# Cross-attention and a routed feed-forward layer: blocks of experts beside attention, and gate and up as three fp32r products

## What was changed

Blocks start at slot 20 instead of 30, so that twelve slots hold a group of attention and a pair of blocks, and there are 60 slots instead of 70. The table is made in seven steps, one after each tile from the second on; a step names the next eight blocks, the last all that are left. The experts' gate and up weights are loaded one expert per slot, and the later tiles of x one per tile. GpSimd centres an expert's weights, ScalarE rounds them to fp32r (wgu_hi), and GpSimd takes the rest (wgu_lo). The transposed rows are split in the same way, by ScalarE and VectorE. Gate and up becomes three fp32r products into one bank, low by high, high by low and high by high. The tile y_in now lies in the memory of a_sb.

```diff
-    EARLY_TILES = 5
-    EARLY = (2 * TOK * EARLY_TILES - E * (P - 1)) // P // 2 * 2
-    F0 = G - 2
+    STEPS = {t: (8 * (t - 1), 8 * t) for t in range(1, NT - 1)}
+    STEPS[NT - 1] = (8 * (NT - 2), BLOCKS)
+    F0 = 5 * KT
...
-        y_in = sb("y_in", [P, 4, KT, 2, D])
+        y_in = a_sb[:, :, :, :, :].rearrange("p n b h j -> p (n b h j)").rearrange("p (n k a d) -> p n k a d", k=KT, a=2, d=D)
...
+            def load_expert(e):
+                wgu_last = wgu_lo[:, e, :].bitcast(F32)
+                sp.dma_start(wgu[0:D - 1, e, 0:M], Wg[e, 0:D - 1, :]).then_inc(wgu_sem[e], 16)
+                sp.dma_start(wgu[0:D - 1, e, M:2 * M], Wu[e, 0:D - 1, :]).then_inc(wgu_sem[e], 16)
+                sp.dma_start(wgu_last[:, 0:M], Wg[e, D - 1:D, :].partition_broadcast(P)).then_inc(wgu_sem[e], 16)
+                sp.dma_start(wgu_last[:, M:2 * M], Wu[e, D - 1:D, :].partition_broadcast(P)).then_inc(wgu_sem[e], 16)
...
             def load_rows(j):
+                for t, (n0, n1) in STEPS.items():
+                    if 2 * j == n0:
+                        sp.wait_ge(S["table_ready"], 2 * t)
+                        if t == NT - 1:
+                            sp.wait_ge(S["pads_saved"], (E + 1) * 16)
+                        sp.wait_ge(S[f"lists_saved{(t - 1) % 2}"], ((t - 1) // 2 + 1) * 2 * KT * 16)
                         sp.wait_ge(S[f"lists_saved{t % 2}"], (t // 2 + 1) * 2 * KT * 16)
...
+                if s < E:
+                    load_expert(s)
+                if k == 1 and t + 4 < NT:
+                    sp.dma_start(x_all[:, t + 4, :, :], x_t[t + 4]).then_inc(x_sem[t + 4], 16)
...
             def gate_up(j):
                 pe.wait_ge(S["T_done"], T_AT["r", j] + 1)
+                pe.wait_ge(S["xlo_done"], j + 1)
                 for i in range(2):
+                    e = expert[2 * j + i]
+                    hi, lo = (w[:, bass.ds(e, 1), :].rearrange("p a m -> p (a m)") for w in (wgu_hi, wgu_lo))
+                    x_hi, x_lo = (x[:, j % 2, i * P:(i + 1) * P] for x in (xrT_hi, xrT_lo))
                     wait(pe, "h_done", 2 * j - 1 + i)
-                    mm(G_ps[i][:, :], xrT[:, j % 2, i * P:(i + 1) * P],
-                       wgu[:, bass.ds(expert[2 * j + i], 1), :].rearrange("p a m -> p (a m)"),
-                       start=True, stop=True).then_inc(S["gu_ready"], 1)
+                    mm(G_ps[i][:, :], x_lo, hi, start=True, stop=False)
+                    mm(G_ps[i][:, :], x_hi, lo, start=False, stop=False)
+                    mm(G_ps[i][:, :], x_hi, hi, start=False, stop=True).then_inc(S["gu_ready"], 1)
...
-                copy(xrT[:, j % 2, :], ps[:, 0:2 * P]).then_inc(S["T_done"], 1)
+                copy(xrT_hi[:, j % 2, :], ps[:, 0:2 * P]).then_inc(S["T_done"], 1)
+
+            def round_weights(e):
+                act.wait_ge(S["wgu_centred"], e + 1)
+                copy(wgu_hi[:, e, :], wgu[:, e, :]).then_inc(S["wgu_rounded"], 1)
...
+            def split(e):
+                pool.wait_ge(S["wgu_rounded"], e + 1)
+                gp.tensor_tensor(wgu_lo[:, e, :], wgu[:, e, :], wgu_hi[:, e, :].bitcast(F32), ALU.subtract).then_inc(S["wgu_split"], 1)
...
-                if KT <= s < KT + 4:
-                    centre(2 * (s - KT))
-                    centre(2 * (s - KT) + 1)
+                if 2 <= s < E + 2:
+                    centre(s - 2)
+                if 4 <= s < E + 4:
+                    split(s - 4)
...
+            def rows_lo(j):
+                dve.wait_ge(S["T_done"], T_AT["r", j] + 1)
+                wait(dve, "gu_ready", 2 * (j - 1))
+                V.tensor_tensor(xrT_lo[:, j % 2, :], T_ps[T_AT["r", j] % 2][:, 0:2 * P], xrT_hi[:, j % 2, :].bitcast(F32), ALU.subtract
+                                ).then_inc(S["xlo_done"], 1)
...
-                if s == (EARLY_TILES + 1) * KT + 2:
-                    table(0)
-                if s == (NT + 1) * KT + 2:
-                    table(1)
+                if k == 3 and t - 2 in STEPS:
+                    table(t - 2)
```

## The computation

```python
# x (16, 256, 128), context (16, 64, 96), 8 heads of 64, 8 experts of width 256
def xattn(x, context):
    q, k, v = heads(x @ Wq), heads(context @ Wk), heads(context @ Wv)
    attn = softmax(einsum('bihd,bjhd->bhij', q, k) * 64 ** -0.5)
    return merge(einsum('bhij,bjhd->bihd', attn, v)) @ Wout + bout
def ffn(r):
    p, idx = top_k(softmax(r @ W_router), 2)
    p = p / (sum(p) + 1e-8)
    gate = silu(einsum('bsd,edm->ebsm', r, W_gate) + b_gate)
    up = einsum('bsd,edm->ebsm', r, W_up) + b_up
    out = einsum('ebsm,emd->ebsd', gate * up, W_out) + b_out
    return weighted_sum(p, out[idx])
x = x + xattn(layernorm(x), ctx)
x = x + ffn(layernorm(x))
```

## Where the time went without the edit

| measure | value |
|---|---|
| time, median of three | 381.8 us |
| profiled execution, its own time | 379.43 us |
| its span from first to last instruction | 377.4 us |
| TensorE (PE) busy | 279.7 us, 74% |
| VectorE (DVE) busy | 205.4 us, 54% |
| GpSimd (POOL) busy | 202.3 us, 54% |
| ScalarE (ACT) busy | 148.9 us, 39% |
| mean granted TensorE clock | 0.904 of full |

### Its profile

One profiled execution on the slowest core, in us unless ns is written; L12 is line 12 of the kernel. 1 busy time (PEld: TensorE's weight loads), 2 busy tenths in 40 slices (PEclk: granted clock), 3 DMA queues, 4 the chain that ended last, 5 costly groups with the idle time before them and its releaser, 6 DMA issues.

```text
span 377.4 us, 6239 instructions
## 1 busy us (share of the span) xinstructions
PE 279.7 (74%) x1440; PEld 191.5 (51%) x1440; DVE 205.4 (54%) x718; ACT 148.9 (39%) x307; POOL 202.3 (54%) x239
## 2 busy tenths in 40 slices
PE   5879409797979696886708999599899999997000
PEld 5645206565646463654407676365566666664000
DVE  1465602787868778599813544632333333333196
ACT  2445302545454644335205657134344544542000
POOL 4222270737676877485655177777765555556200
PEclk9999956999999999899857999789999999999555
DMA  7049970302213130402224024332342222110496
GB/s 196 0 118 308 283 190 0 76 10 73 56 56 87 56 84 23 104 25 69 64 50 111 23 78 109 105 108 63 103 107 77 77 67 73 49 41 28 152 324 191
DMA packets 48807, 35.98 MB, mean 95 GB/s; under 512 B 6177, under 2 KB 45751, under 8 KB 48772
## 3 DMA queue, kind: packets, MB, share of 16 engines
q1 hardware_dynamic: 40196, 25.05, 25.4%
q0 software_dynamic: 4352, 8.43, 7.0%
q10 hardware_dynamic: 4224, 2.10, 1.9%
HBM read 18.15 MB, written 11.64 MB: 79 GB/s over the span
## 4 chain that ended last, share of the span: by engine, by line
PE 41%; DVE 16%; POOL 11%; issue 10%; SPq 8%; DMA 8%; ACT 5%; DVEq 1%; POOLq 0%; ACTq 0%
PE G_ps L479 11%; PE O_ps L394 6%; PE Y_ps L498 5%; POOL expert_rows_scratch L714 5%; PE T_ps L489 4%; POOL token_rows_scratch L733 4%; PE S_ps L371 3%; DMA expert_rows_scratch<-xn_b,slot 3%; SPq L258 2%; PE T_ps L358 2%; DVE x_all L982 2%; DVE x_all L977 2%; PE T_ps L361 2%; ACT xn_a L586 2%; ACT pT L568 2%
## 5 line engine op out<-in xcount | busy, mean ns | idle before, releaser
L733 POOL DMA_INDIRECT token_rows_scratch<-y_sb,xr x72 | 70.6, 981 | 40.2 <-DVE y_sb L941 22.8
L479 PE MATMUL G_ps<-wgu,xrT 128*128 x144 | 70.2, 611 | 0.0
L705 POOL TENSOR_TENSOR probs<-probs,r_inv 128x512 f32<-128x512 f32 x32 | 33.4, 1044 | 50.1 <-DVE r_inv L824 49.7
L394 PE MATMUL O_ps<-b_sb,pT 128*128 128x128 f32 x256 | 40.3, 305 | 20.2 <-ACT pT L568 19.4
L931 DVE TENSOR_TENSOR h_sb<-G_ps,g_act 128x256 f32<-128x256 f32 x72 | 29.8, 422 | 36.6 <-ACT g_act L608 36.4
L394 PEld LDWEIGHTS O_ps<-b_sb,pT 128*128 128x128 f32 x256 | 34.2, 207 | 29.0 <-ACT pT L568 26.2
L498 PEld LDWEIGHTS Y_ps<-wo,hT 128*128 128x128 f32 x288 | 38.0, 195 | 21.1 <-issue 20.6
L812 DVE TENSOR_REDUCE s_max<-S_ps 128x8 f32<-128x512 f32 x32 | 22.0, 688 | 44.5 <-PE S_ps L371 44.4
L941 DVE TENSOR_TENSOR y_sb<-Y_ps,bo_all 128x128 f32<-128x128 f32 x72 | 17.7, 286 | 45.3 <-issue 29.6
L498 PE MATMUL Y_ps<-wo,hT 128*128 x288 | 38.9, 279 | 3.4 <-DVE y_sb L941 3.4
L613 ACT COPY hT<-T_ps 128x512 f32<-128x512 f32 x36 | 21.0, 584 | 49.3 <-PE T_ps L489 49.3
(11 more groups left out here) (138 smaller groups left out, 410.2 us busy)
## 6 DMA issues: line engine op xcount, KB each, us to landing
xr<-expert_rows_scratch SPq DMA_DIRECT2D x72, 64.5 KB, 1.8
b_sb<-bs SPq DMA_DIRECT2D x32, 128.0 KB, 2.9
y_in<-token_rows_scratch SPq DMA_DIRECT2D x8, 512.0 KB, 5.0
x_all<-in_x_dram SPq DMA_DIRECT2D x8, 256.0 KB, 4.6
xn_b<-xn_a SPq DMA_DIRECT2D x8, 256.0 KB, 2.8
out_dram<-x_all ACTq DMA_DIRECT2D x8, 256.0 KB, 4.4
token_rows_scratch<-y_sb,xr POOLq DMA_INDIRECT x72
wgu<-in_L_ffn_W_gate_dram SPq DMA_DIRECT2D x1, 1024.0 KB, 8.5
```

What stands on the lines that cost most here:

```text
L394: last = mm(O_ps[:, k * D:(k + 1) * D], pT[:, g % 2, q, :], b_sb[:, t % 2, k // 2, q, :], start=False, stop=(k == KT - 1 and q == HP - 1))
L479: mm(G_ps[i][:, :], xrT[:, j % 2, i * P:(i + 1) * P], wgu[:, bass.ds(expert[2 * j + i], 1), :].rearrange("p a m -> p (a m)"), start=True, ...
L705: gp.tensor_tensor(probs[:, g % 4, :, :], probs[:, g % 4, :, :], r_inv[:, g % 2, :].unsqueeze(2).to_broadcast([P, H, J]), ALU.mult).then_i ...
L733: gp.indirect_dma_start(results, bass.IndirectOffsetOnAxis(ap=xr[:, j % NXR, i, D:ROW].bitcast(U32), axis=0), y_sb[:, j % 3, i, :], None, ...
```

## Expected

In blocks alone the chain of waits was taken to lie on TensorE, 3.53 us per gate and up step. 382 - 13 + 3 - 5 - 35 + 38 = 370, taken as 366 for better-filled TensorE idle time; 8 in 10 between 346 and 386.

## Timing with the edit

Change in run time: +12.8%.

The changed kernel takes 431.0 us (median of four runs) against 381.5 us: the ratio is 1.128 (95% interval 1.121 to 1.135), slower by 13%. One of the four runs, at 436.7 us, was in a slower state and is left out of the ratio. The profiled execution took 430.07 us, its span is 428.3 us.

What follows compares the result with a forecast made beforehand.

Steps and rivals of the forecast that it cites:

- Loading one expert per slot: In attention, a 9.20 us queue issue delays the copies of b_sb; one expert per slot should remove most of that, about -13 us.
- The centring and splitting on GpSimd: Work added on GpSimd for the experts' weights, claimed to give back about 3 us.
- Six fp32r products: Gate and up on TensorE: estimated 0.27 us each in succession, 1.6 us at most, perhaps 1.3, against 1.72.
- blocks alone: Last stretch, without attention or scatters: from 3.53 to about 3.2 us, some 15 left on that path, -5 us.
- Starting the blocks ten slots earlier: Ten slots of blocks alone go, 10 x 3.53 = -35 us; twelve slots now carry attention and a block, +38 us.
- twelve mixed slots of 8.5 us: Slots with attention and a block: 8.5 us each against 5.3 for attention, +3.2 x 12 = +38 us.
- The strongest way to the other side: Silu, hidden and next softmax wait through table loads; mixed slots 10 us, about 388 us; slower by over 1% given 0.16.

## Afterwards

### Why the prediction was wrong

The forecast was 366 us and faster; it came out at 431.0 us and slower. One step failed, and it carries the result.

**Loading one expert per slot was to remove most of a stall, -13 us; it made it larger, +58 us by attention group 8.** The step put no cost on issuing the weights one expert at a time, and passed over a number in the diff: gate and up are now loaded as 127 rows, because row 127 holds the bias beforehand. Such a transfer moves at the rate of one of the 16 DMA engines. In the kernel before, given loads of 127 rows, the DMA share was 0.07 at 24 GB/s while only these ran; with its own loads of 128 rows it had been 1.08 at 359 GB/s, with other loads beside them. Two of the slow loads per expert, about 5.4 us each, also held up the issue of everything behind them in the same queue, first the copies of b_sb, the context's projected rows that the attention output multiplies. TensorE waited 47.9 us for those, where it had waited 15.5. A second path went through GpSimd, which stood 61.9 us at the centring for the weights, with attention's probabilities behind it in its fixed order: TensorE waited 23.1 us for these, where it had waited 5.0.

The loads of 127 rows are the main cause of the slowdown, and this was shown from both sides. With the 127 rows cut into 112 and 15, and nothing else changed, the kernel took 364.8 us instead of 431.0. With 127 rows in the bulk loads of the kernel before, that kernel took 463.2 us instead of 381.7. With 122 and 5 rows it took 388.6 us, and an issue stood 2.5 us instead of 5.4, near the half that two engines would give. The number of transfers is not the cause, since the cut kernels have more of them. Nor is the centring and splitting of weights per slot, which the cut kernels keep. With the rows cut into 112 and 15 the saving that had been forecast as 13 us came for the most part: group 8 was reached at 69.7 us, and at 67.1 in the version with fp32 products, against 78.4 in the kernel before.

**The centring and splitting on GpSimd was to cost 3 us.** In the kernel with 112 and 15 rows the stretch from group 8 to 20, in which four of its sixteen GpSimd operations stand, 1.27 us each, was 6.7 us longer than before (67.3 against 60.7 us). TensorE's wait for GpSimd's probabilities grew by 4.8 us there, from 1.7 to 6.5. The term looks too small, but two steps of the table on VectorE stand in that stretch as well, and no run took either away.

**Six fp32r products were put at 1.3 to 1.6 us against 1.72, and blocks alone at 3.2 us a pair against 3.53.** That was right: the products start 0.235 us apart, with 0.32 us behind the first, so that six take about 1.5 us, and a pair took 3.21 us. But with the loads mended, three fp32r products took 364.8 us and one fp32 product 360.3 us. The products' gain of 4.6 us behind attention was met by a loss of 6.2 us beside it, where the granted clock averaged 0.95 with fp32r and 1.00 without; by an estimate from these means the clock makes at most 4.5 us of that loss, and the rest is open. The forecast of -5 us was right for its stretch and left out the other.

**Starting the blocks ten slots earlier was put at -35 for slots saved and +38 for twelve mixed slots of 8.5 us.** A mixed slot, which holds an attention group and a pair of blocks, took 8.07 us in the changed kernel (88.8 us for 11), near the estimate. The base was wrong: the last eleven attention groups had taken 71.4 us in the kernel before, 6.5 each and not 5.3, since the table and the first two pairs stood in that part, with a wait of 9.6 us for the first pair's rows. So the mixed slots cost 17.4 us, not 38, and the part behind them fell by 33.3 us, which holds the gain of the products too. With the 112 and 15 rows and fp32 products, where the order stands without them, the same two parts came to +13.8 and -27.8 us. That kernel took 360.3 us, 21 us less than the kernel before, where the terms for the loads, the centring and the order (-13, +3, -35 and +38) had summed to -7.

**The strongest way to the other side was named as mixed slots of 10 us through the change of ScalarE's tables, 388 us.** The table loads came (23 against 5 on the lines that change between Exp and Silu), and the mixed slots still took 8 us. The kernel became slower by another way.

### What to carry to other kernels

Read the shape of a transfer as well as its bytes: leaving one row out of 128 took a load from the rate of many DMA engines to that of one (24 GB/s), and what paid was everything behind it in the same queue, and everything behind the engine that waited for it. When a row has to be kept out, cut the rest into pieces that spread over the engines (112 and 15 here), even if that makes more transfers. A low DMA share, near 1/16, beside long issues on the queue is the sign to look for in a profile.

### What the hardware showed that was not expected

- A load of 127 partitions from DRAM ran at 24 GB/s with a DMA share of 0.07, and the next issue on its queue stood for about as long as it ran: 41.70 and 44.56 us behind two loads of 1.04 MB (which at 24 GB/s take about 43 us), 5.4 us behind 127 KB, 2.5 us behind 122 rows, 0.4 us behind 112 rows.
- fp32r products of 512 columns started 0.235 us apart, against 0.43 us for each of the two records of an fp32 product (1.72 us for four). Beside attention the kernel with the fp32r products had a mean granted clock of 0.95, and 0.72 and 0.82 in two shorter stretches, where the one in fp32 had 1.00. Over the mixed slots the three profiles with fp32r gave 0.95 to 0.96; in fp32 there is one profile, and what ties the clock to the products was not tested.
